# Neighbour sums as plain products, and score columns turned by VectorE

**Profiler page.** The page is one execution under the profiler, slowest core; times in us unless marked ns, Lnnn a source line. Parts: engine busy times, 40 slices in busy tenths (PEclk is TensorE's granted clock), DMA queues, the critical chain, the costliest instruction groups (busy, mean ns, idle before and its releaser), DMA issues.

```text
span 2673.5 us, 49134 instructions
## 1 busy us (share of the span) xinstructions
PE 2616.1 (98%) x15445; PEld 2260.3 (85%) x15445; DVE 2054.4 (77%) x5196; ACT 1695.3 (63%) x4334; POOL 1289.9 (48%) x1361
## 2 busy tenths in 40 slices
PE   7999999999999999999999999999999999999995
PEld 6888888888888888888888888888888888888884
DVE  7877777878777878777878777878777878777765
ACT  5556666666666666666666666666666666666553
POOL 1335554445554445554445554445554445554452
PEclk9999999999999999999999999999999999999997
DMA  5211011111011111111111011111011111011100
GB/s 166 74 31 41 29 43 35 48 41 49 29 43 35 49 41 49 29 43 35 49 41 49 29 43 35 48 41 49 29 43 35 48 41 49 29 43 35 29 13 20
DMA packets 135982, 113.77 MB, mean 43 GB/s; under 512 B 10115, under 2 KB 120718, under 8 KB 135694
## 3 DMA queue, kind: packets, MB, share of 16 engines
q1 hardware_dynamic: 115998, 92.73, 12.0%
q10 hardware_dynamic: 19696, 17.44, 2.0%
HBM read 93.07 MB, written 17.08 MB: 41 GB/s over the span
## 4 chain that ended last, share of the span: by engine, by line
PE 93%; DVE 1%; ACT 1%; issue 1%; POOL 0%; POOLq 0%; DVEq 0%; ACTq 0%
PE psum L920 59%; PE psum L765 10%; PE psum L833 6%; PE psum L908 3%; PE psum L957 3%; PE psum L907 3%; PE psum L822 2%; PE psum L782 2%; PE psum L850 1%; PE psum L849 1%; PE psum L894 1%; PE psum L813 1%; PE psum L841 0%; ACT x L1166 0%; DVE stats L1326 0%
## 5 line engine op out<-in xcount | busy, mean ns | idle before, releaser
L920 PE MATMUL psum<-ht_h,whh_h 128*128 128x512 f32 (+1 forms) x1188 | 487.8, 411 | 0.7 <-ACT g_z L1149 0.7
L920 PE MATMUL psum<-ag_h,wc_h 128*128 128x512 f32 (+1 forms) x1188 | 483.7, 407 | 2.7 <-issue 1.8
L920 PE MATMUL psum<-ag_h,wc_l 128*128 128x512 f32 (+1 forms) x1188 | 463.1, 390 | 0.0
L920 PE MATMUL psum<-ag_l,wc_h 128*128 128x512 f32 (+1 forms) x1188 | 463.1, 390 | 0.0
L920 PE MATMUL psum<-ht_h,whh_l 128*128 128x512 f32 (+1 forms) x1188 | 462.9, 390 | 0.0
L920 PE MATMUL psum<-ht_l,whh_h 128*128 128x512 f32 (+1 forms) x1188 | 462.4, 389 | 0.0
L1551 POOL TENSOR_TENSOR ht<-ht,g_n 128x512 f32<-128x512 f32 (+1 forms) x198 | 259.2, 1309 | 384.1 <-ACT g_n L1154 383.9
L1494 POOL TENSOR_SCALAR rstd<-moments 128x2 f32<-128x2 f32 x256 | 80.2, 313 | 613.8 <-DVE moments L1330 609.1
L1145 ACT ACTIVATE g_r<-psum,bias_rz 128x512 f32<-128x512 f32 (+1 forms) x198 | 132.8, 671 | 242.1 <-PE psum L920 240.8
L920 PEld LDWEIGHTS psum<-ht_h,whh_l 128*128 128x128 f32 x1188 | 224.9, 189 | 51.1
L920 PEld LDWEIGHTS psum<-ag_h,wc_l 128*128 128x128 f32 x1188 | 223.6, 188 | 49.6
(11 more groups left out here) (158 smaller groups left out, 6907.9 us busy)
## 6 DMA issues: line engine op xcount, KB each, us to landing
first_scores<-first_kept SPq DMA_DIRECT2D x116, 256.0 KB, 4.0
adj_i<-in_adj_dram SPq DMA_DIRECT2D x128, 128.0 KB, 3.7
x_in<-in_x_dram SPq DMA_DIRECT2D x64, 256.0 KB, 4.5
out_dram<-out_t ACTq DMA_DIRECT2D x64, 256.0 KB, 2.1
part<-in_adj_dram SPq DMA_DIRECT2D x32, 256.0 KB, 3.1
adj_g<-in_adj_dram SPq DMA_DIRECT2D x31, 256.0 KB, 5.2
last_scores<-last_kept SPq DMA_DIRECT2D x59, 128.0 KB, 3.0
last_kept<-score_rows SPq DMA_DIRECT2D x59, 1.0 KB
```

The costliest lines, as they stand in the source:

```text
L920: last = mm(dst, s, m, start=(first and k == 0), stop=(last_part and k == len(flat) - 1))
```

**Timings so far.**

| what | before |
|---|---|
| time, median of 3 runs | 2676.07 us |
| the profiled execution: time, span | 2675.17 us, 2673.5 us |
| TensorE busy | 2616.1 us, 98% of the span |
| VectorE busy | 2054.4 us, 77% |
| ScalarE busy | 1695.3 us, 63% |
| GpSimd busy | 1289.9 us, 48% |
| transposes of score columns, L813, on TensorE | 118 + 116 |
| copies of score rows, L1060, on ScalarE | 117, 41.7 us |
| VectorE, low part of turned node rows, L1442 | 128, 88.0 us |
| VectorE, high part of first node rows, L1397 | 33, 22.1 us |
| VectorE, a copy of 128x256 from PSUM, L1253 | 0.41 to 0.43 us |
| GpSimd, low parts of node rows, L1528 and L1542 | 64 and 33, 96.5 and 77.7 us |

**Reference program.**

```python
# layer 0: 4-head attention (layer 3: one head of the same kind)
Wh = (X @ W).reshape(B, N, H, F)
e = leaky_relu(e_src[:, :, None, :] + e_dst[:, None, :, :], 0.2)   # e_src, e_dst: columns of scores
alpha = softmax(where(A > 0, e, -1e9), axis=2)
Hout = elu(einsum('bijh,bjhf->bihf', alpha, Wh))
# layer 1: three GRU steps on sums over neighbours
for i in range(3):
    aggr = einsum('bst,bsd->btd', adj != 0, h @ weight[i])
    h = gru_cell(aggr, h, w_ih, w_hh, b_ih, b_hh)
# layer 2: relations 1 to 4, kept apart by the value in adj (here 0 or 1)
h = einsum('rbnm,bmd->rbnd', masks, x)
y = einsum('rbnd,rdo->bno', h, weight) + bias
```

**Change tried.** Neighbour sums become one product of plain float32 numbers, from node rows and masks that are no longer split. The steps that split rows are gone; the relation layer's bias goes to a tile of its own. VectorE turns the last 32 columns of `wh` in blocks of 32x32, and the score rows, now in four pieces on different partitions, are stored by four DMAs. The steps in `HALF` stand in another order, and the transposed adjacency has two buffers in place of one.

```diff
 # gru_agg, TensorE
-                    pe.wait_ge(s_nd_l, turned_back(k, l - 1, 0 if k else 1) + len(units(k)) - 1)
+                    pe.wait_ge(s_nd, turned_back(k, l - 1, 0 if k else 1) + len(units(k)) - 1)
+                rows = hn if l else x1[k % 3]
                 for q in each(k):
-                    dst = LIGHT[:, i, q * P:(q + 1) * P]
-                    mm(dst, hn_h[:, q, c * P:(c + 1) * P], edges[k % 2][:, q, :], start=True, stop=False)
-                    last = mm(dst, hn_l[:, q, c * P:(c + 1) * P], edges[k % 2][:, q, :], start=False, stop=True)
+                    last = mm(LIGHT[:, i, q * P:(q + 1) * P], rows[:, q, c * P:(c + 1) * P], edges[k % 2][:, q, :], start=True, stop=True)
 # neighbours (relation layer), TensorE
                 for c in range(C):
                     for q in range(2):
-                        at = (2 * c + q) * P
-                        mm(dst[:, at:at + P], x2_h[:, q, c * P:(c + 1) * P], mask[:, q, :], start=True, stop=False)
-                        last = mm(dst[:, at:at + P], x2_l[:, q, c * P:(c + 1) * P], mask[:, q, :], start=False, stop=True)
+                        last = mm(dst[:, (2 * c + q) * P:(2 * c + q + 1) * P], x2[b][:, at + q, c * P:(c + 1) * P], mask[:, q, :], start=True, stop=True)
 # att_rows: from TensorE (two transposes) and ScalarE (a copy) to VectorE
-                for q in range(2):
-                    last = turn(LIGHT[0:L.heads, i, q * P:(q + 1) * P], wh[w][:, q, D + L.heads:D + 2 * L.heads], ident[:])
-                f(score_rows[r][0:L.heads].rearrange("h q n -> h (q n)"), LIGHT[0:L.heads, i, 0:2 * P], ACT.Copy).then_inc(L.rows_ready, 1)
+                end = D + 2 * L.heads
+                nc.vector.transpose(score_rows[r][:], wh[w][:, :, end - TURN:end]).then_inc(L.rows_ready, 1)
 # att_rows, SyncE
-                sp.dma_start(L.kept[n % 2].rearrange("q h n -> h q n"), score_rows[i][0:L.heads]).then_inc(L.rows_kept, 16)
+                for b in range(P // TURN):
+                    rows = score_rows[i][(b + 1) * TURN - L.heads:(b + 1) * TURN]
+                    sp.dma_start(L.kept[n % 2][:, :, b * TURN:(b + 1) * TURN].rearrange("q h n -> h q n"), rows).then_inc(L.rows_kept, 16)
 # gone: gru_nodes0 (VectorE, GpSimd), rel_split (ScalarE, GpSimd), gru_turn's share of VectorE
-                tt(hn_l[:, rows, :].rearrange("p q d -> p (q d)"), LIGHT[:, i, :], hn_h[:, rows, :].rearrange("p q d -> p (q d)").bitcast(F32),
-                   ALU.subtract).then_inc(s_nd_l, 1)
 # rel_bias, GpSimd
+                pool.wait_ge(s_x2, u + 1)
+                tt(x2_b[:], x2[b][:, at:at + 2, :], bias_rel[:].unsqueeze(1).to_broadcast([P, 2, D]), ALU.add).then_inc(s_x2b, 1)
```

More of the change, by code:

```diff
@@ L37 @@
          "pre_pen": 1, "rows": 2, "pre_t": 2, "pre_pt": 2, "pre_hn": 1, "pre_y": 1,
-         "post_pen": 2, "post_t": 1, "post_pt": 1, "post_hn": 1, "post_y": 1, "x2s": 1, "h1": 1, "mt": 1, "adjt": 1, "x3": 2,
+         "post_pen": 2, "post_t": 1, "post_pt": 1, "post_hn": 1, "post_y": 1, "x2s": 1, "h1": 1, "mt": 1, "adjt": 2, "x3": 2,
          "adjg": 1, "nodes": 1, "agg": 1, "prep": 4, "scan": 3, "adjf": 1, "out": 1, "yr": 1, "yf": 1, "x1": 3}
@@ L41 @@
     "pre_load": ("adj", "x", "pre_pen"), "post_load": ("adj", "post_pen", "adjf"),
-    "att_xt": ("light", "xt"), "att_rows": ("light",), "att_direct": ("light",),
+    "att_xt": ("light", "xt"), "att_direct": ("light",),
     "att_pt": ("light",), "att_pv": ("light",),
-    "rel_adjt": ("light", "adjt"), "rel_split": ("x2s",), "rel_mask": ("mt",),
+    "rel_adjt": ("light", "adjt"), "rel_bias": ("x2s",), "rel_mask": ("mt",),
     "rel_h1": ("light", "h1"), "rel_y1": ("light", "yr"),
     "rel_rest": ("light",), "rel_norm": ("x3",),
-    "gru_load": ("adjg",), "gru_nodes0": ("nodes",), "gru_turn0": ("light",),
+    "gru_load": ("adjg",), "gru_turn0": ("light",),
     "gru_agg": ("light",), "gru_turn": ("light",), "gru_fin": ("light", "yf"),
@@ L77 @@
 HALF = """
-gru_z(-1,1,1)  rel_split(-2,1)  gru_new(-1,1,0)  att_rows(pre,1,0)  rel_adjt(-2,1)  rel_y1(-2,0)  rel_rest(-2,0)
+rel_adjt(-2,1)  rel_y1(-2,0)
+gru_z(-1,1,1)  rel_rest(-2,0)  gru_n(-1,1,1)
 gru_in(-1,1,1)
[L80 to L84, removed]
@@ L91 @@
-gru_r(0,0,1)  att_rows(pre,1,1)  rel_rest(-2,1)  att_norm(post,-3,1)  post_load(-1,0)
-gru_z(0,0,1)  att_pt(post,-2,0,0)  att_norm(pre,1,0)
-gru_in(0,0,1)
+gru_agg(0,0,0)
+gru_agg(0,0,1)  att_exp(post,-3,1)  rel_norm(-2,0)  att_res(post,-3,1)  att_spread(pre,1,0,0)  att_spread(pre,1,0,1)
+        att_scores(pre,1,0,0)  att_store(post,-3,0)
+gru_hn(0,0,0)
+gru_rzh(0,0,0)  att_scores(pre,1,0,1)  att_xt(post,-2,0)  pre_load(1,1)
+gru_r(0,0,0)  rel_mask(-2,1)  att_prob(pre,1,0)
+gru_z(0,0,0)
+gru_in(0,0,0)
@@ new lines @@
+gru_hn(0,0,1)  att_wh(post,-2,0,0)  att_wh(post,-2,0,1)  gru_new(-1,1,1)  att_pt(pre,1,0,0)  gru_split(-1,1)
+        att_pt(pre,1,0,1)  att_rows(post,-2,0)  att_spread(post,-2,0,0)
+gru_rzh(0,0,1)  att_xt(pre,1,1)  gru_n(0,0,0)  att_pv(pre,1,0)  gru_new(0,0,0)  gru_turn(-1,1,0)  rel_h1(-2,1)
+        att_norm(post,-3,1)  att_exp(pre,1,0)  att_wh(pre,1,1,0)
+gru_r(0,0,1)  gru_turn(-1,1,1)  rel_y1(-2,1)  att_wh(pre,1,1,1)
+gru_z(0,0,1)  att_rows(pre,1,1)  rel_rest(-2,1)  att_scores(post,-2,0,0)
@@ L94 @@
+gru_in(0,0,1)  gru_n(0,0,1)  att_res(pre,1,0)
 gru_agg(-1,2,0)
-gru_agg(-1,2,1)  att_pv(post,-2,0)  att_spread(pre,1,1,0)  att_spread(pre,1,1,1)  gru_n(0,0,1)  gru_new(0,0,1)
-        att_scores(pre,1,1,0)
+gru_agg(-1,2,1)  gru_new(0,0,1)  att_prob(post,-2,0)  gru_split(0,0)
 gru_hn(-1,2,0)
[L98 to L101, removed]
@@ L111 @@
[L111 to L116, removed]
+gru_rzh(-1,2,0)  rel_norm(-2,1)  gru_load(1)  att_spread(pre,1,1,0)  att_pt(post,-2,0,0)
@@ new lines @@
+gru_r(-1,2,0)  att_pv(post,-2,0)  att_xt(post,-2,1)  att_norm(pre,1,0)  att_spread(pre,1,1,1)  att_store(post,-3,1)
+        att_scores(pre,1,1,0)  att_scores(pre,1,1,1)
+gru_z(-1,2,0)  gru_turn(0,0,0)  att_exp(post,-2,0)
+gru_in(-1,2,0)
+gru_hn(-1,2,1)  post_load(-1,0)  att_prob(pre,1,1)  gru_n(-1,2,0)  gru_turn(0,0,1)
+gru_rzh(-1,2,1)
+gru_r(-1,2,1)  att_pt(pre,1,1,0)  pre_load(2,0)  att_res(post,-2,0)
+gru_z(-1,2,1)
+gru_in(-1,2,1)  att_wh(post,-2,1,0)  gru_new(-1,2,0)  att_pt(pre,1,1,1)  att_wh(post,-2,1,1)  att_rows(post,-2,1)
@@ new lines @@
+gru_agg(0,1,0)  gru_n(-1,2,1)
+gru_agg(0,1,1)  gru_new(-1,2,1)
+gru_hn(0,1,0)  att_pv(pre,1,1)  att_exp(pre,1,1)
+gru_rzh(0,1,0)  att_res(pre,1,1)  att_spread(post,-2,1,0)  gru_fin(-1,0)  rel_bias(-1,0)  att_norm(pre,1,1)
+gru_r(0,1,0)
+gru_z(0,1,0)  att_norm(post,-2,0)  rel_adjt(-1,0)  rel_mask(-1,0)  att_scores(post,-2,1,0)  gru_fin(-1,1)  gru_norm(-1,0)
+        att_prob(post,-2,1)
+gru_in(0,1,0)
+gru_hn(0,1,1)  gru_turn0(1,0)
+gru_rzh(0,1,1)  att_pt(post,-2,1,0)  gru_n(0,1,0)  att_xt(pre,2,0)  rel_h1(-1,0)
@@ L117 @@
+gru_r(0,1,1)  att_wh(pre,2,0,0)  gru_new(0,1,0)  att_wh(pre,2,0,1)  post_load(-1,1)  rel_bias(-1,1)  gru_norm(-1,1)
+        att_rows(pre,2,0)  att_pv(post,-2,1)  gru_turn0(1,1)
 """
@@ L126 @@
         prep_mul(1,2)  att_norm(pre,0)  scan(6)  scan(7)  att_direct(pre,1,1)  prep_mul(2,0)  pre_load(2)  prep_w3()
[L127 removed]
+        gru_turn0(0,0)  att_xt(pre,2)  scan(8)  att_prob(pre,1)  prep_mul(2,1)  prep_mul(2,2)  att_pt(pre,1,0)
         att_pt(pre,1,1)  prep_hh(0)  att_wh(pre,2,0)  gru_turn0(0,1)  prep_hh(1)  prep_hh(2)  att_wh(pre,2,1)
@@ L144 @@
 gru_hn(0,1,0)
-gru_rzh(0,1,0)  scan(14)  gru_nodes0(1)  pre_load(3)  att_xt(pre,3)
+gru_rzh(0,1,0)  scan(14)  pre_load(3)  att_xt(pre,3)
 gru_r(0,1,0)  scan(15)  scan(16)
@@ L183 @@
 gru_r(1,1,0)
-gru_z(1,1,0)  scan(29)  att_wh(pre,5,1)  scan(30)  scan(31)  gru_nodes0(2)
+gru_z(1,1,0)  scan(29)  att_wh(pre,5,1)  scan(30)  scan(31)
 gru_in(1,1,0)
@@ L187 @@
 gru_rzh(1,1,1)  gru_fin(0,1)  gru_turn0(2,0)  gru_turn0(2,1)  att_direct(pre,5,0)  gru_norm(0,1)  gru_n(1,1,0)
-gru_r(1,1,1)  rel_split(0)
+gru_r(1,1,1)  rel_bias(0)
 gru_z(1,1,1)
@@ L220 @@
 gru_agg(-1,1,1)
-gru_hn(-1,1,0)  gru_fin(-2,1)  gru_norm(-2,0)  rel_split(-3)  rel_adjt(-3)
+gru_hn(-1,1,0)  gru_fin(-2,1)  gru_norm(-2,0)  rel_bias(-3)  rel_adjt(-3)
 gru_rzh(-1,1,0)
@@ L229 @@
 gru_z(-1,1,1)
-gru_in(-1,1,1)  gru_new(-1,1,0)  rel_h1(-3)  att_pt(post,-4,0)  gru_n(-1,1,1)  rel_split(-2)  rel_y1(-3)  rel_rest(-3)
+gru_in(-1,1,1)  gru_new(-1,1,0)  rel_h1(-3)  att_pt(post,-4,0)  gru_n(-1,1,1)  rel_bias(-2)  rel_y1(-3)  rel_rest(-3)
         gru_new(-1,1,1)  rel_adjt(-2)  att_pv(post,-4)  gru_split(-1,1)  gru_turn(-1,1,0)  rel_norm(-3)  att_norm(post,-5)
@@ L243 @@
 gru_in(-1,2,1)  gru_n(-1,2,1)  rel_y1(-2)  gru_new(-1,2,1)  att_prob(post,-3)  att_pt(post,-3,0)  rel_rest(-2)  gru_fin(-1,0)
-        att_pv(post,-3)  gru_norm(-1,0)  post_load(-1)  rel_split(-1)  rel_norm(-2)  rel_adjt(-1)  att_xt(post,-2)
+        att_pv(post,-3)  gru_norm(-1,0)  post_load(-1)  rel_bias(-1)  rel_norm(-2)  rel_adjt(-1)  att_xt(post,-2)
         rel_mask(-1)  att_exp(post,-3)  att_res(post,-3)  att_wh(post,-2,0)  rel_h1(-1)  att_wh(post,-2,1)
@@ L252 @@
 SCANS = 32
```

(105 more changed lines are left out.)

29 lines of the change are left out of this document (4 added, 25 removed).

**Estimate beforehand.** TensorE was taken to bound the kernel: 1024 x 0.11 + 117 x 0.22 = 138 us off 2676 gave 2538 us; about 5 us of new waits, less about 1 us at the end, made 2542 us, range 2527 to 2575.

**Outcome.** New time over old: 0.9875, so faster.

| what | before | after |
|---|---|---|
| time, median of 4 runs | 2675.16 us | 2642.18 us |
| ratio of the runs, 95% interval | | 0.9875 (0.9863 to 0.9887) |
| span of the profiled execution | 2673.5 us | 2641.4 us |
| TensorE busy, and the rest of the span | 2616.1, 57.4 us | 2589.5, 51.9 us |
| TensorE instructions | 15445 | 15211 |

What follows compares the result with a forecast made beforehand.

Steps and rivals of the forecast that it cites:

- The neighbour sums: In the GRU (768) and relation layer (256), one of two products per sum leaves TensorE: 1024 x 0.11 us.
- the remaining product: The plain 128-column product left in each neighbour sum, priced at 0.11 us from line 833, unchanged from a split product.
- The rival that was named: Plain products cost 0.108 us per 64 columns; only transposes' 26 us saved, 40 us new waits: about 2690 us; slower 0.03.
- The 5 us that the forecast added for new waits: About 5 us for waits the reordered program opens on a TensorE with less work to hide them.
- The transposes: The 234 transposes of score columns leave TensorE: 117 pairs at 0.22 us, put at 25.7 us.
- The four small stores run ahead of their use: In each unit, the four stores of score rows were claimed to finish before they are needed; no time added.
- That TensorE sets the time: From 1160 to 2500 us TensorE is busy 1339.87 of 1340 us; work removed from it comes off the time.

**Why the prediction was wrong, and what held.**

**The main cause.** The neighbour sums were forecast to lose half of their instructions, 1024 x 0.11 = 112 us. They lost none: the kernel before issued 2048 instructions for them (two rounded products for each of 1024 sums), and the kernel after issues 2048 for 1024 plain products. Each plain float32 product stands in the trace as two instructions on TensorE. Three measurements show it. The changed lines are counted twice in the trace (1024 and 512 at line 900, 512 at line 843). With the sums alone made plain, TensorE had the same 15445 instructions and the kernel took 2671.27 us against 2674.86. With one product of rounded numbers for each sum, TensorE had 1024 instructions fewer and the kernel took 2550.07 us.

**The step that failed** was the price of "the remaining product". It was put at 0.11 us for 128 plain columns, from rows of line 833 of the kernel before (the attention's products of weights and nodes), which were read as 0.108 us for a plain product of 64 columns and 0.215 us for one of 256. Those rows are prices of instructions. In the kernel after a plain product of 128 columns took two instructions of 1.78 / 16 = 0.111 us each, 0.22 us, twice the price assumed. The 16 pieces of line 833 in the chain of waits before are one unit's 2 graphs x 4 heads = 8 products, and the program has 64 units x 8 = 512 of them, where the trace before counts 1024 instructions:

```profile
L833 PE MATMUL psum<-wh,first_turned 128*128 128x64 f32 x1024 | 121.4, 272 | 0.0
```

The program's own number beside this count would have shown the factor of two before anything ran. A plain product of 256 columns takes 2 x 0.215 = 0.43 us, where a product of rounded numbers with 258 columns took 1.43 / 12 = 0.12 us in the chain of waits of the kernel after. At 128 columns the ratio is only 2, since the rounded instruction there takes as long (0.11 us) as one of the two plain ones.

The Trainium skill's page "FP8 and Floating Point Precision", section "TensorE Precision Notes", says that true FP32 takes four passes through the array. If a rounded product is taken for one pass, the trace comes close to that with 0.43 against 0.12 us (3.6) at 256 columns, and does not with 0.22 against 0.11 us (2) at 128. In the trace the product is two instructions, and each of them took 1.8 times as long per column as the rounded one at 256 columns (0.215 / 256 against 0.119 / 258 us).

**The rival that was named** held that plain products cost 0.108 us for every 64 columns, so that the halved sums save nothing. The sums did save nothing, but by another mechanism: the price is that of an instruction (0.108 us with 64 columns, 0.111 us with 128), and there are two to a product. Its 40 us of new waits did not come in the kernel as it was changed, so the time stayed below its 2690 us. The 5 us that the forecast added for new waits did not come either: TensorE's idle time fell from 57.4 to 51.9 us.

**The transposes** were put at 25.7 us. Leaving them out of the kernel before, with nothing in their place, saved 20.9 us (2655.0 against 2675.85), 0.090 us each. The term was real, and the measured saving is about a fifth smaller.

**"The four small stores run ahead of their use"** held only in the new order of the steps. With the score rows alone moved to VectorE and the old order kept, the kernel took 2736.87 us, 62 us more than before: four stores at 0.54 to 0.58 us each and a late turn delayed the scores, and TensorE waited 65.4 us for them. In the kernel after, TensorE waits 5.1 us there. The order makes the difference. From the issue of the transfer that spreads the scores over the partitions to their first use, two units in a row have 4.8 and 4.4 us in the old order with the sums alone made plain, 10.2 and 11.6 us when only the order is changed after that, and 8.4 and 7.5 us in the kernel after, with its four stores. The new order alone, with the transposes and one store put back, took 2710.61 us, 39.3 us more than the same kernel in the old order (2671.27 us), so it pays only together with the new way of the rows. VectorE's turn was run in the old order with split sums and one buffer of the transposed adjacency only, so what the plain sums and the second buffer add to this is not shown.

**That TensorE sets the time** held. Taking 98.5 us of its work away, by one rounded product for each sum, shortened the kernel by 92.1 us, and VectorE, at 77% of that span, did not stop it.

**The sum, as measured.** Of the span's 32.1 us, 26.6 are TensorE's busy time and 5.5 its idle time. Run by run, the transposes give 20.9 us and the plain sums 3.6 us through shorter waits. The other 8.5 of the 33.0 us come only with sums, score rows and order changed together, and were not separated.

**What to carry to other kernels.**

Before an instruction's time is used as the price of an operation, count the line's instructions in the trace and the operations in the program; here a plain float32 product counted double on TensorE, and two products of split fp32r numbers at 128 columns cost the same (2674.86 against 2671.27 us). When TensorE is busy all the time, its instruction count is the first thing to compare between two kernels: here 15445, 15211 and 14187 gave 2675, 2642 and 2550 us, as long as no new wait arose. A step that moves to another engine may need another place in the order (2736.87 us in the old one; 2642.18 in the new, there with plain sums as well), and a wait for small stores on one queue can hold up the loads behind it: with the turn moved up in the old order, GpSimd waited 22.3 us in 30 places for the GRU's adjacency, and 0.2 us in one place in the kernel after.

**What the runs showed of the hardware that was not expected.**

- A plain float32 product was two instructions in the trace (512 products of 64 columns were 1024 records), while a float32 transpose was one (117 pairs were 234 records).
- An instruction with 128 columns of weights took about 0.11 us in the chain whether it moved 64 plain columns (1.73 / 16 us), 128 plain ones (1.78 / 16 us), or 128 rounded ones (0.11 us).
- VectorE turned a 128x64 tile in blocks of 32x32 in 0.24 us. The Trainium skill's page "VectorE: DVE Perf Modes", section "The three transpose paths", says that it turns only within blocks of 32x32, and the four pieces on different partitions that this program stores apart agree with it.
- A store of one piece of the last layer's score row (0.2 KB) took SyncE 0.54 us to issue; the whole row in one store took 0.26 us. For the first layer, whose pieces have four partitions, it was 0.29 us a piece against 0.27 us for the whole; why the last layer's pieces take longer was not settled.
